# Layer 0 experts with features on partitions and first weights loaded per tile; layer 1's last scatters issued from the experts' part

## The chip, the cores and the metric

The kernel runs on one core of one Trainium2 chip. The metric is the device time of one execution in microseconds (us), the median over the runs. A core has five engines with a sequencer each: PE (TensorE, matmuls; its weight loads are told apart as PEld), DVE (VectorE), ACT (ScalarE), POOL (GpSimd) and SP (SyncE, which here only issues DMA transfers).

## The reference, cut to what matters

x is 16 sequences of 256 tokens with 256 features, float32. Four layers follow one another; each has gated attention and a gated feed-forward part. The change touches two of these parts.

The feed-forward of layer 0 has its own attention and then a mixture of 8 experts, 2 per token:

```python
topw, topi = jax.lax.top_k(probs, TOPK)                 # TOPK = 2 of E = 8
h1 = jnp.einsum('bsd,edf->ebsf', mla_out, w1) + b1[:, None, None, :]   # 256 -> 512
h1 = jax.nn.gelu(h1, approximate=False)
h2 = jnp.einsum('ebsf,efd->ebsd', h1, w2) + b2[:, None, None, :]       # 512 -> 256
moe_out = jnp.einsum('bse,ebsd->bsd', combine, h2)
return hs + 0.3 * moe_out
```

The feed-forward of layer 1 has 64 experts, 8 per token, of 128 places each, and a shared expert through which all tokens go:

```python
x_buf = jnp.zeros((E * C + 1, x.shape[1]), x.dtype).at[idx].set(x[tok])  # the scatter
xb = x_buf[:E * C].reshape(E, C, -1)
g, u = jnp.einsum('ecd,edf->ecf', xb, w_gate), jnp.einsum('ecd,edf->ecf', xb, w_up)
y = jnp.einsum('ecf,efd->ecd', jax.nn.silu(g) * u, w_down)
return routed + shared
```

## The kernel before

The program is a row of blocks. In a block every engine runs its own list of instructions, and they meet only at semaphores. A block ends when all five have come to its end. Between most blocks POOL clears 100 semaphores (`zero_semaphores`, lines 44 to 50).

**Layer 0's experts.** `dispatch_slots` (line 640) sorts the token copies by expert into tiles of 128 rows, 72 tiles in all (`SLOT_TILES`). Its SP list loads all of the experts' weights into SBUF (lines 665 to 672: `b1` broadcast to all partitions, and for 8 experts `w1` and `w2` of 512 KB each), while POOL scatters the tokens' rows `m` to `m_slots` in HBM, 64 indirect transfers (line 745). `experts_of_two` (line 753) then works tile by tile. Tile n belongs to one expert, whose number stands in `tile_expert` and is read into a register of the engine that needs it (`value_load`, lines 832 and 880). SP loads the tile's 128 rows (line 790). In step n of its list PE does, for the tiles as given: the first product (`hidden(n)`, line 809, with the turned rows stationary and 512 columns of `w1` moving, so that the result has tokens on partitions), the transposes of the rows of tile n+1 (`turn_rows`, line 800), four transposes of the gelu's result of tile n-1 (`turn_hidden`, line 818), and the second product of tile n-2 (`outputs`, line 826). DVE copies the turned rows (line 872), adds the bias (line 865) and copies the turned hidden values (line 877). ACT does the gelu on 128x512 (line 906), copies the output out of PSUM (line 912) and issues its store (line 914). Buffers go by pairs: `rows`, `mT`, `pre`, `hid`, `hT`, `y`.

**Layer 1's scatters.** `attention_stage` (line 53) runs layer 1's attention, with the routing of layer 1's experts woven in. For each of the 16 batches DVE works out the places of 2 x 8 x 128 token copies (the last step is line 1118, which raises `slots`), and POOL issues 16 indirect transfers to `x_slots` (`scatter`, lines 1023 to 1033). The last lines of POOL's list (233 and 234) are the two parts of batch 15's scatter. The next block, in `routed_experts` (line 1951), begins with 16 tiles of the shared expert (`HEAD`), which need no scattered row. Its SP list loads the weights of four experts (lines 2042 and 2045), waits for all scatters, and loads the rows `xs` of four experts (line 2051). POOL's first work there is the output of the first routed expert.

## Time and profile before

| | us |
|---|---|
| median of 3 runs | 5300.53 |
| lowest and highest run | 5288.02, 5303.69 |
| the profiled execution, time | 5297.21 |
| the profiled execution, span from first to last instruction | 5295.3 |
| PE busy | 4043.2 (76%) |
| DVE busy | 2997.5 (57%) |
| ACT busy | 2066.8 (39%) |
| POOL busy | 1294.6 (24%) |

The profile is one execution. Its span is 1.9 us shorter than its time. "Busy" counts instructions that compute; register instructions and the issue of DMA transfers are not in it. Matmul records overlap, so PE's records touch one another when it works without a pause. Layer 0's experts lie at 1263.7 to 1568 us, the end of layer 1's attention at 2700 to 2735 us, and layer 1's experts after it.

### The profile page before, as it was taken

Reading aid. Unit: us, or ns where it says so; the run is one execution under the profiler, and the core shown is the slowest. Engines: PE = TensorE matmul, PEld = TensorE weight load, DVE = VectorE, ACT = ScalarE, POOL = GpSimd, SP = SyncE. Lnnn points to the kernel's source line nnn. Section 1 sums busy time; section 2 is a strip of 40 time slices with the busy share of each in tenths; the row PEclk is TensorE's granted clock in tenths of the full one; section 3 lists DMA queues with packets and bytes.
Section 4 is the critical chain, followed back from the end, with each engine's and each line's share of the span. In section 5 each row is a group of like instructions: output and inputs, shape, how many; then the busy total and the mean of one; then the engine's idle time right before and its main releaser. Section 6 shows DMA issues by size and latency. Waiting matters only on the chain. (4 is left out here: it accounts for less than half of the span.)

```text
span 5295.3 us, 85483 instructions
## 1 busy us (share of the span) xinstructions
PE 4043.2 (76%) x24668; PEld 2796.1 (53%) x24669; DVE 2997.5 (57%) x8695; ACT 2066.8 (39%) x4726; POOL 1294.6 (24%) x1681
## 2 busy tenths in 40 slices
PE   5787388854981999999959837778979999967606
PEld 3554255522751666666648725555646666643205
DVE  4666577731333666777743357773136666663685
ACT  2777133411220555555512214443125555532471
POOL 3443111113004033333324424441100000010161
PEclk8999688866995999999979969999989999988858
DMA  5443322222115210000008744341010000010001
GB/s 122 89 91 68 104 51 47 51 102 73 63 60 177 75 48 31 12 10 7 2 24 214 200 126 90 82 86 28 0 32 19 14 16 17 12 54 0 0 0 64
DMA packets 222251, 312.84 MB, mean 59 GB/s; under 512 B 39943, under 2 KB 175455, under 8 KB 213794
## 3 DMA queue, kind: packets, MB, share of 16 engines
q1 hardware_dynamic: 183970, 264.37, 19.1%
q0 software_dynamic: 27648, 36.18, 2.9%
q10 hardware_dynamic: 10368, 9.44, 0.5%
q8 instruction: 84, 1.38, 0.1%
q14 instruction: 181, 1.48, 0.1%
HBM read 190.21 MB, written 138.94 MB: 62 GB/s over the span
## 5 line engine op out<-in xcount | busy, mean ns | idle before, releaser
L1031 POOL DMA_INDIRECT x_slots<-L1fh,L1fslot_of x256 | 252.5, 986 | 78.3 <-issue 78.3
L1319 DVE TENSOR_REDUCE L3nmax<-L3score 128x1 f32<-128x512 f32 x256 | 174.6, 682 | 144.5 <-PE L3score L457 142.8
L1906 PE MATMUL L3fb<-L3fdownT,x 128*128 128x256 f32 x384 | 87.1, 388 | 218.1 <-DVE x L1874 217.8
L1327 ACT ACTIVATE L1prob<-L1score,L1nmax 128x256 f32<-128x256 f32 x512 | 239.1, 477 | 31.8 <-DVE L1nmax L569 18.8
L569 DVE TENSOR_REDUCE L1nmax<-L1score 128x2 f32<-128x512 f32 x256 | 174.8, 683 | 114.2 <-PE L1score L460 93.2
L2540 DVE CUSTOM_DVE_ANT_0 L0masked<-L0score,L0maskrows 128x256 f32<-128x256 f32 x512 | 192.2, 420 | 78.7 <-issue 75.7
L392 ACT COPY L1pT<-L1ptp 128x512 f32<-128x512 f32 x256 | 150.2, 587 | 204.2 <-PE L1ptp L473 195.5
L2545 DVE TENSOR_REDUCE L2nmax<-L2score 128x2 f32<-128x512 f32 x256 | 170.9, 686 | 98.3 <-PE L2score L2733 97.0
L577 PE MATMUL L1work<-L1stream,L1wkv 128*128 128x256 f32 x512 | 125.3, 389 | 128.4 <-DMA L1stream<-in_ctxT 126.0
L392 ACT COPY L3pT<-L3ptp 128x512 f32<-128x512 f32 x256 | 150.2, 587 | 167.5 <-PE L3ptp L473 167.2
L2655 ACT ACTIVATE L0fprobT<-L0ftscore 128x512 f32<-128x512 f32 x256 | 147.5, 602 | 169.2 <-PE L0ftscore L2750 167.7
L2545 DVE TENSOR_REDUCE L0fnmax<-L0fscore 128x2 f32<-128x512 f32 x256 | 173.0, 685 | 59.7 <-PE L0fscore L2733 58.4
L183 POOL TENSOR_TENSOR L3rstd<-L3mv,eps 128x2 f32<-128x2 f32 x48 | 9.3, 195 | 770.8 <-DVE L3mv L248 770.8
L1906 PEld LDWEIGHTS L3fb<-L3fdownT,x 128*128 128x128 f32 x384 | 72.5, 193 | 233.1 <-DVE x L1874 220.8
L473 PE MATMUL L1ptp<-ident,L1prob 128*128 128x128 f32 x1024 | 166.7, 286 | 25.2 <-DVE L1prob L275 24.3
L1324 ACT ACTIVATE L3prob<-L3score,L3nmax 128x512 f32<-128x512 f32 x256 | 177.5, 693 | 19.4 <-DVE L3nmax L1319 17.8
L872 DVE COPY moe0mT<-moe0tp 128x256 f32<-128x256 f32 x72 | 30.6, 425 | 272.5 <-PE moe0tp L800 272.5
L275 DVE TENSOR_SCALAR L1prob<-L1prob,L1rden 128x256 f32<-128x256 f32 x512 | 171.5, 377 | 9.1
L473 PEld LDWEIGHTS L3ptp<-ident,L3prob 128*128 128x128 f32 x1024 | 107.1, 141 | 127.5 <-issue 73.4
L473 PE MATMUL L3ptp<-ident,L3prob 128*128 128x128 f32 x1024 | 167.9, 286 | 7.2 <-DVE L3prob L275 5.7
L2655 ACT ACTIVATE L0probT<-L0tscore 128x512 f32<-128x512 f32 x256 | 152.5, 596 | 50.8 <-PE L0tscore L2750 49.8
L2733 PE MATMUL L2score<-L2ks,L2qs 96*128 96x256 bf16 x512 | 108.6, 298 | 79.0 <-DVE L2nmax L2545 56.3
(523 smaller groups left out, 11090.5 us busy)
## 6 DMA issues: line engine op xcount, KB each, us to landing
L1fwgu<-in_L1fwgu SPq DMA_DIRECT2D x64, 384.0 KB, 4.1
L0ks<-k_parts SPq DMA_DIRECT2D x96, 128.0 KB
L1fwd<-in_L1fwd SPq DMA_DIRECT2D x64, 192.0 KB, 4.2
L2ks<-k_parts SPq DMA_DIRECT2D x96, 128.0 KB
x_slots<-L1empty SPq DMA_DIRECT2D x8, 1344.0 KB, 14.8
L1fxs<-x_slots SPq DMA_DIRECT2D x64, 168.0 KB, 4.6
m_slots<-L0fnothing SPq DMA_DIRECT2D x9, 1024.0 KB, 11.2
moe0rows<-m_slots SPq DMA_DIRECT2D x72, 128.0 KB, 2.0
```

Of the source, the lines that this page charges most:

```text
L275: ins = nc.vector.tensor_scalar(prob[h % 4][:, t * n:(t + 1) * n], prob[h % 4][:, t * n:(t + 1) * n], rden[:, p, t:t + 1], None, ALU.mult)
L392: nc.scalar.copy(pT[p][:, :, :].rearrange("p a b -> p (a b)"), ptp[:, :]).then_inc(S["pT_copied"], 1)
L473: mm = nc.tensor.transpose(ptp[:, to * P:(to + 1) * P], prob[p][:, k * P:(k + 1) * P], keep["ident"][:, :])
L569: return nc.vector.tensor_reduce(nmax[:, p, :], bank[:, :].rearrange("p (t k) -> p t k", t=QT), AX.X, ALU.max, negate=True)
L1031: nc.gpsimd.indirect_dma_start(dram["x_slots"], bass.IndirectOffsetOnAxis(slot_of[par][:, t, k:k + 1], 0), rows[par][:, t, :], None, bound ...
L1319: return nc.vector.tensor_reduce(nmax[:, p, 0:1], bank[:, :], AX.X, ALU.max, negate=True)
L1324: return nc.scalar.activation(prob[:, :], bank[:, :], ACT.Exp, bias=nmax[:, p, 0:1], accum_out=sums[:, p, 0:1])
L1327: ins = nc.scalar.activation(prob[:, t * SEQ:(t + 1) * SEQ], bank[:, t * SEQ:(t + 1) * SEQ], ACT.Exp, bias=nmax[:, p, t:t + 1], accum_out= ...
L1906: mm = nc.tensor.matmul(yp[q % 2][:, 0:D], oq[q % 2][:, k * P:(k + 1) * P], wT["down"][:, k, :], start=(k == 0), stop=(k == FT - 1))
L2540: ins = nc.vector.tensor_tensor_reduce(mask["masked"][h % 2][:, at], score[h % 2][:, at], mask["rows"][:, at], -1.0, FAR, ALU.add, ALU.min ...
L2545: nc.vector.tensor_reduce(nmax[buf][:, :, h], score[h % 2][:, :].rearrange("p (t k) -> p t k", t=QT), AX.X, ALU.max, negate=True).then_inc ...
L2655: nc.scalar.activation(probT[h % (2 * G)][:, :], tscore[h % 2][:, :], ACT.Exp).then_inc(S["exp"], 1)
```

## The change

In layer 0's experts:

- The first product is done the other way round: `w1` is stationary, in 4 x 2 pieces of 128x128, and the 128 turned rows move. The result has features on partitions, so it can be the second product's operand at once. The four transposes of the hidden values and their copy on DVE go.
- The bias is now one number per partition. It goes into the gelu on ACT, which is cut into four instructions of 128x128. DVE fetches the expert's bias, 128x4, into a small tile.
- `w1` is no longer kept in SBUF. SP loads the tile's own 512 KB, with the tile's rows, into one of four buffers, and for that reads the expert's number itself. `rows` has four buffers too.
- The copy of the output moves from ACT to DVE, and the issue of its store from ACT to SP.
- PE's list has one tile less of lead: `outputs` works on tile n-1.

In layer 1 the 16 scatters of batch 15 move from the end of POOL's list in the attention's block to the start of its list in the experts' block.

```diff
@@ attention_stage, POOL
                 route["scatter"](pool, BATCH - 2, 0, 1)
-                route["scatter"](pool, BATCH - 1, 1, 0)
-                route["scatter"](pool, BATCH - 1, 1, 1)
@@ dispatch_slots, SP
                 sp.dma_start(keep["b1"][:, :, :], dram["L0fb1"]).then_inc(S["experts_loaded"], 16)
                 for e in range(E):
-                    for n in ("w1", "w2"):
...
+                    sp.dma_start(keep["w2"][:, e, :].rearrange("p (k f) -> p k f", f=D),
+                                 dram["L0fw2"][e].rearrange("(k p) f -> p k f", p=P)).then_inc(S["experts_loaded"], 16)
@@ experts_of_two, SP
-                        wait(sp, S["turned"], n - 1)
-                        sp.dma_start(rows[par][:, :], dram["m_slots"][bass.ds(n * P, P), :]
-                                     ).then_inc(S["stream"][par], 16)
+                    def load(n, b):
+
+                        wait(sp, S["hidden"], n - 3)
+                        sp.dma_start(rows[b][:, :], dram["m_slots"][bass.ds(n * P, P), :]
+                                     ).then_inc(S["stream"][b], 16)
+                        e = sp.value_load(keep["tile_expert"][0:1, bass.ds(n, 1)], min_val=0, max_val=E - 1)
+                        sp.dma_start(w1[b][:, :, :], dram[L + "w1"][bass.ds(e, 1), :, :].rearrange(
+                            "a (k p) f -> p (a k) f", p=P)).then_inc(S["stream"][b], 16)
+
+                    def store(n, par):
+                        sp.wait_ge(S["copied"], n + 1)
+                        sp.dma_start(dram["m_results"][bass.ds(n * P, P), :], y[par][:, :]
+                                     ).then_inc(S["stored"][par], 16)
+                    for n in range(4):
+                        load(n, n)
+                    store(0, 0)
+                    with sp.Fori(1, SLOT_TILES // 4) as i:
+                        for b in range(4):
+                            load(4 * i + b, b)
+                            store(4 * i + b - 3, 1 - b % 2)
@@ experts_of_two, PE
-                    def turn_rows(n, half, par):
-                        pe.wait_ge(S["stream"][par], 16 * (half + 1))
+                    def turn_rows(n, quarter, b):
+                        pe.wait_ge(S["stream"][b], 32 * (quarter + 1))
...
-                        wait(pe, S["hidden_biased"], n - 1)
-                        for k in range(KT):
-                            mm = nc.tensor.matmul(hp[par][:, :], mT[par][:, k * P:(k + 1) * P],
-                                                  w1[:, bass.ds(e, 1), k * F:(k + 1) * F].rearrange("p a f -> p (a f)"),
-                                                  start=(k == 0), stop=(k == KT - 1))
+                        wait(pe, S["act"], n - 1)
+                        for f in range(FT):
+                            for k in range(KT):
+                                mm = nc.tensor.matmul(hp[par][:, f * P:(f + 1) * P], w1[b][:, k, f * P:(f + 1) * P],
+                                                      mT[par][:, k * P:(k + 1) * P], start=(k == 0), stop=(k == KT - 1))
...
-                    def turn_hidden(n, par):
...
+                    def run(n, quarter, b, more=True, lead=1):
+                        hidden(n, b)
                         if more:
-                            turn_rows(n + 1, half + par, 1 - par)
-                        if lead >= 1:
-                            turn_hidden(n - 1, 1 - par)
-                        if lead >= 2:
-                            outputs(n - 2, par, expert(n - 2))
+                            turn_rows(n + 1, quarter + (b + 1) // 4, (b + 1) % 4)
+                        if lead >= 1:
+                            outputs(n - 1, 1 - b % 2, expert(n - 1))
@@ experts_of_two, DVE
+                    def take_bias(n, par, e):
...
+                        nc.vector.tensor_copy(own_bias[par][:, :], b1[:, bass.ds(e, 1), :].rearrange("p a f -> p (a f)")
+                                              ).then_inc(S["hidden_biased"], 1)
...
+                    def finish(n, half, par, e):
+                        dve.wait_ge(S["y"], n + 1)
+
+                        wait(dve, S["stored"][par], 16 * half)
+                        nc.vector.tensor_copy(y[par][:, :], yp[par][:, :]).then_inc(S["copied"], 1)
...
+                    def run(n, half, par, more=True, lead=1):
+                        take_bias(n, par, expert(n))
+                        if more:
+                            copy_turned(n + 1, 1 - par)
+                        if lead >= 1:
+                            finish(n - 1, half - 1 + par, 1 - par, None)
@@ experts_of_two, ACT
-                        nc.scalar.activation(hid[par][:, :], pre[par][:, :], ACT.Gelu).then_inc(S["act"], 1)
...
+                        for f in range(FT):
+                            ins = nc.scalar.activation(hT[par][:, f * P:(f + 1) * P], hp[par][:, f * P:(f + 1) * P],
+                                                       ACT.Gelu, bias=own_bias[par][:, f:f + 1])
@@ routed_experts, POOL
+                    for t in range(QT):
+                        for k in range(K):
+                            nc.gpsimd.indirect_dma_start(
+                                dram["x_slots"], bass.IndirectOffsetOnAxis(keep["slot_of"][1][:, t, k:k + 1], 0),
+                                keep["rows"][1][:, t, :], None, bounds_check=E * CAP - 1, oob_is_err=False
+                            ).then_inc(S["scattered"][1], 16)
                     by_groups(pool, run)
```

How the order of instructions changes is shown at three places. The rows give the line, the instruction, what it writes and reads, and what it waits for. First PE, in the loop of layer 0's experts: one step up to the start of `outputs`, before.

```order
L809 ISA
L809 MATMUL moe0hp<-moe0w,moe0mT 128x512
L809 ISA
L809 MATMUL moe0hp<-moe0w,moe0mT 128x512
L797 ISA
L800 MATMUL moe0tp<-ident,moe0rows 128x128 x2
L818 MATMUL moe0htp<-ident,moe0hid 128x128 x4
L832 ISA
L832 TENSOR_LOAD tile_expert
```

The same step of PE with the change (`moe0w_1` is one of the four buffers of `w1`):

```order
L815 MATMUL moe0hp<-moe0mT,moe0w_1 128x128 x8
L804 MATMUL moe0tp<-ident,moe0rows 128x128 x2
L829 ISA
L829 TENSOR_LOAD tile_expert
L829 ISA x2
```

Two products of 512 columns have become eight of 128, and the four transposes of `moe0hid` are gone. Then SP in the same loop, before: two tiles.

```order
L790 ISA [waits turned]
L790 DMA moe0rows0<-m_slots 128x256
L790 ISA [waits turned]
L790 DMA moe0rows1<-m_slots 128x256
```

SP with the change, from one tile's load to the next tile's rows:

```order
L776 ISA [waits hidden]
L776 DMA moe0rows0<-m_slots 128x256
L778 ISA
L778 TENSOR_LOAD tile_expert
L778 ISA x2
L779 ISA
L779 DMA moe0w1_0<-in_L0fw1 128x2x512
L783 REGISTER_ALU
L784 ISA [waits copied]
L784 DMA m_results<-moe0y1 128x256
L776 ISA [waits hidden]
L776 DMA moe0rows1<-m_slots 128x256
```

The store's wait for `copied` now stands ahead of the next tile's two loads. Last, POOL from the end of the attention's block of layer 1 to the experts' block, before:

```order
L1031 DMA x_slots<-L1fh,L1fslot_of 8192x336 x10
L1027 TENSOR_TENSOR L1rtick<-eps 128x1 [waits slots,route_tick]
L1031 DMA x_slots<-L1fh,L1fslot_of 8192x336 x16
L149 UNCONDITIONAL_BRANCH
L47 UNCONDITIONAL_BRANCH [waits barrier_Pool_Activation_PE_DVE_SP_gather]
L50 ISA x100
```

POOL with the change:

```order
L1007 DMA x_slots<-L1fh,L1fslot_of 8192x336 x10
L149 UNCONDITIONAL_BRANCH
L47 UNCONDITIONAL_BRANCH [waits barrier_Pool_Activation_PE_DVE_SP_gather]
L50 ISA x100
L46 UNCONDITIONAL_BRANCH
L2133 UNCONDITIONAL_BRANCH [waits barrier_Pool_Activation_PE_DVE_SP_gather]
L2151 DMA x_slots<-L1fh,L1fslot_of 8192x336 x16
```

Batch 15's 16 transfers stand behind the barrier and the 100 clears now. They no longer wait for `slots`, which the barrier covers.

## Rows read from the trace of the kernel before

**Rows 1.** Totals by stretch: busy us and instructions by engine, PE's clock, DMA share, GB/s.
```profile
1170.00:1180.00 10.00, 0.00 (x0) 0.00 (x0) 0.00 (x0) 0.00 (x0) 7.78 (x8) 0.50 1.07 386
1275.00:1560.00 285.00, 285.00 (x1251) 200.38 (x1250) 114.84 (x280) 69.86 (x139) 0.00 (x0) 1.00 0.20 63
2784.00:3022.00 238.00, 230.54 (x1749) 207.93 (x1748) 85.94 (x354) 56.84 (x141) 108.04 (x124) 1.00 0.88 226
700.00:900.00 200.00, 169.69 (x1235) 110.42 (x1234) 146.36 (x477) 79.21 (x170) 37.99 (x94) 0.87 0.21 47
```

**Rows 2.** Timeline of layer 0's experts: start, duration, engine, line, operation, count, [idle before].
```profile
1403.64 0.38 PE L800 MATMUL moe0tp<-ident,moe0rows 128*128 128x128 f32 x2
...
1404.06 0.42 DVE L872 COPY moe0mT<-moe0tp 128x256 f32<-128x256 f32 x1 [2.43 <-PE moe0tp L800]
...
1404.30 1.89 PE L826 MATMUL moe0yp<-moe0w,moe0hT 128*128 x8
...
1406.03 1.88 PE L809 MATMUL moe0hp<-moe0w,moe0mT 128*128 x4
1406.22 0.37 ACT L912 COPY moe0y<-moe0yp 128x256 f32<-128x256 f32 x1 [0.46 <-PE moe0yp L826]
...
1406.76 0.34 ACTq L914 DMA_DIRECT2D m_results<-moe0y  x1
...
1408.40 1.89 PE L826 MATMUL moe0yp<-moe0w,moe0hT 128*128 x8
```

**Rows 3.** Timeline of weight loads, layer 1's router, 64 columns moving.
```profile
2539.92 0.97 PEld L1127 LDWEIGHTS L1work<-L1router,L1rhT 128*128 128x128 f32 x8 [1.31 <-DVE L1hT L1256]
```

**Rows 4.** Timeline of PE, layer 1's shared tiles.
```profile
2777.37 1.04 PE L2106 MATMUL L1feu<-L1fxT,L1fwsgu 128*96 128x128 f32 x8
2778.24 0.38 PE L2088 MATMUL L1fet<-ident,L1fown 128*128 128x128 f32 x2
...
2783.91 0.38 PE L2088 MATMUL L1fet<-ident,L1fxs 128*128 128x128 f32 x2
```

**Rows 5.** Timeline of SP, layer 1's experts: transfers with addresses from a register.
```profile
2905.71 0.33 SPq L2042 DMA_DIRECT2D L1fwgu<-in_L1fwgu  x1
2906.24 0.34 SPq L2045 DMA_DIRECT2D L1fwd<-in_L1fwd  x1
```

**Rows 6.** Timeline of DVE; it reads the expert's number ahead of this copy.
```profile
1276.93 0.42 DVE L872 COPY moe0mT<-moe0tp 128x256 f32<-128x256 f32 x1 [1.17 <-PE moe0tp L800]
```

**Rows 7.** DMA issues: KB each, median us from issue to landing.
```profile
L1fwgu<-in_L1fwgu SPq DMA_DIRECT2D x64, 384.0 KB, 4.1
...
moe0rows<-m_slots SPq DMA_DIRECT2D x72, 128.0 KB, 2.0
...
moe0w<-in_L0fw SPq DMA_DIRECT2D x16, 512.0 KB, 11.0
...
L0cT<-in_ctxT SPq DMA_DIRECT2D x16, 256.0 KB, 2.7
```

**Rows 8.** Timeline of the start of layer 0's experts.
```profile
1263.69 3.16 SPq L790 DMA_DIRECT2D moe0rows<-m_slots  x3
...
1265.80 0.69 PE L800 MATMUL moe0tp<-ident,moe0rows 128*128 128x128 f32 x2 [108.05 <-DMA moe0rows<-m_slots]
```

**Rows 9.** Timeline of the end of layer 1's attention and the next block's start.
```profile
2704.37 0.17 DVE L1118 CAST L1fslot_of<-L1slotf 128x16 uint32<-128x16 f32 x1
...
2705.43 0.99 POOL L1031 DMA_INDIRECT x_slots<-L1fh,L1fslot_of  x1 [0.54 <-issue]
...
2724.61 0.97 POOL L1031 DMA_INDIRECT x_slots<-L1fh,L1fslot_of  x1 [0.30 <-issue]
2735.49 0.34 SPq L2042 DMA_DIRECT2D L1fwgu<-in_L1fwgu  x1
```

**Rows 10.** Timeline of the end of layer 1's feed-forward and the next block.
```profile
3074.67 1.29 DVE L2268 TENSOR_TENSOR x<-x,L1frows 128x512 f32<-128x512 f32 x2
3082.89 0.37 SPq L2371 DMA_DIRECT2D L2wq<-in_L2wq  x1
```

More of the change, by code:

```diff
@@ L794, in _ @@
+                    for n in range(SLOT_TILES - 3, SLOT_TILES):
+                        store(n, n % 2)
+                    for par in range(2):
+                        sp.wait_ge(S["stored"][par], 16 * SLOT_TILES // 2)
                 @block.tensor
                 def _(pe):
-                    def turn_rows(n, half, par):
-                        pe.wait_ge(S["stream"][par], 16 * (half + 1))
+                    def turn_rows(n, quarter, b):
+                        pe.wait_ge(S["stream"][b], 32 * (quarter + 1))
@@ L812, in hidden, with outputs @@
+                        for f in range(FT):
+                            for k in range(KT):
+                                mm = nc.tensor.matmul(hp[par][:, f * P:(f + 1) * P], w1[b][:, k, f * P:(f + 1) * P],
+                                                      mT[par][:, k * P:(k + 1) * P], start=(k == 0), stop=(k == KT - 1))
                         mm.then_inc(S["hidden"], 1)
-                    def turn_hidden(n, par):
+                    def outputs(n, par, e):
                         pe.wait_ge(S["act"], n + 1)
-                        wait(pe, S["raw"], n - 1)
-                        for k in range(FT):
-                            mm = nc.tensor.transpose(htp[par][:, k * P:(k + 1) * P], hid[par][:, k * P:(k + 1) * P],
-                                                     keep["ident"][:, :])
-                        mm.then_inc(S["back"], 1)
@@ L822, in outputs @@
-                    def outputs(n, par, e):
-                        pe.wait_ge(S["raw"], n + 1)
                         wait(pe, S["copied"], n - 1)
@@ L832, in expert @@
                         return pe.value_load(keep["tile_expert"][0:1, bass.ds(n, 1)], min_val=0, max_val=E - 1)
-                    def run(n, half, par, more=True, lead=2):
-                        hidden(n, par, expert(n))
+                    def run(n, quarter, b, more=True, lead=1):
+                        hidden(n, b)
                         if more:
-                            turn_rows(n + 1, half + par, 1 - par)
+                            turn_rows(n + 1, quarter + (b + 1) // 4, (b + 1) % 4)
@@ L839, in run @@
                         if lead >= 1:
-                            turn_hidden(n - 1, 1 - par)
-                        if lead >= 2:
-                            outputs(n - 2, par, expert(n - 2))
+                            outputs(n - 1, 1 - b % 2, expert(n - 1))
                     turn_rows(0, 0, 0)
                     for n in range(4):
+                        run(n, 0, n, lead=n)
+                    with pe.Fori(1, SLOT_TILES // 4 - 1) as i:
+                        for b in range(4):
+                            run(4 * i + b, i + 0, b)
@@ new lines, in _, with copy_turned, expert @@
+                    for b in range(4):
+                        run(SLOT_TILES - 4 + b, SLOT_TILES // 4 - 1, b, more=b < 3)
+                    outputs(SLOT_TILES - 1, 1, expert(SLOT_TILES - 1))
+                @block.vector
+                def _(dve):
+                    def take_bias(n, par, e):
+                        wait(dve, S["act"], n - 1)
+                        wait(dve, S["hidden_biased"], n)
+                        nc.vector.memset(keep["scratch"][:, 0:1], 0.0)
+                        nc.vector.tensor_copy(own_bias[par][:, :], b1[:, bass.ds(e, 1), :].rearrange("p a f -> p (a f)")
+                                              ).then_inc(S["hidden_biased"], 1)
+                    def copy_turned(n, par):
+                        dve.wait_ge(S["turned"], n + 1)
+                        wait(dve, S["hidden"], n - 1)
+                        nc.vector.tensor_copy(mT[par][:, :], tp[:, :]).then_inc(S["turn_copied"], 1)
+                    def finish(n, half, par, e):
+                        dve.wait_ge(S["y"], n + 1)
+                        wait(dve, S["stored"][par], 16 * half)
+                        nc.vector.tensor_copy(y[par][:, :], yp[par][:, :]).then_inc(S["copied"], 1)
+                    def expert(n):
+                        return dve.value_load(keep["tile_expert"][0:1, bass.ds(n, 1)], min_val=0, max_val=E - 1)
+                    def run(n, half, par, more=True, lead=1):
[4 more added lines that the diff above has]
+                            finish(n - 1, half - 1 + par, 1 - par, None)
+                    copy_turned(0, 0)
+                    for n in range(4):
@@ L851, in _ @@
                     run(n + 1, n // 2, 1, more=False)
[L852 to L898 removed]
+                    finish(n + 1, n // 2, 1, None)
                 @block.scalar
@@ L922, in _ @@
                             gelu(2 * i + par, par)
-                            store(2 * i + par - 2, i - 1, par)
-                    for par in range(2):
-                        store(SLOT_TILES - 2 + par, SLOT_TILES // 2 - 1, par)
-                    for par in range(2):
-                        act.wait_ge(S["stored"][par], 16 * SLOT_TILES // 2)
             zero_semaphores(nc, S["all"])
```

88 lines of the change are left out of this document (15 added, 73 removed).

## The prediction

> **What bounds the kernel now.** I read the totals by stretch first, to see which engine is full where the change works. In layer 0's experts PE is busy for 285.0 of 285 us at a clock of 1.00, while DVE has 114.8, ACT 69.9 and the DMA engines a share of 0.20 [rows 1]. So PE sets the pace there, and the other engines' work lies beside it. Then I read the timeline of one tile. The second product of one tile starts at 1404.30 and that of the next at 1408.40, so a tile takes 4.10 us [rows 2]. Of this the second product takes 1.73 (1404.30 to 1406.03), six transposes take 0.66 (1403.64 to 1404.30), that is 0.11 each, and the rest, 1.71, is the first product [rows 2]. Last I read the end of layer 1's attention. DVE ends at 2704.54. POOL then issues 16 scatters, from 2705.43 to 2725.58 with one each 1.28 us, and the next block starts at 2735.49 [rows 9]. PE, DVE and ACT do nothing in these 31 us.
>
> **Layer 0, PE's own work per tile.** The four transposes go: -0.44. The first product changes from 4 records of 512 columns to 16 of 128 columns (a float32 product leaves two records). A record of 128 columns with a 96-wide weight takes 0.109: eight lie between 2777.37 and 2778.24 [rows 4]. Here the weights are 128 wide, which could cost more. But eight 128-wide loads with only 64 columns moving take 0.97 together [rows 3], so 0.12 each at most, with the last one's own length still in it. I take 0.11, the spacing without that length. So it is 16 x 0.11 = 1.76 against 1.71 (1.92 by the upper bound). PE's floor is then 18 x 0.11 + 1.73 = 3.71 us, 0.39 under the 4.10.
>
> **Layer 0, what else each tile needs.** DVE drops the copy of 128x512 and the bias addition, and gets a 128x4 copy and the output's copy of 128x256, 0.42 as the one like it [rows 2]. ACT does four gelus of 128x128, each below the 0.37 of its 128x256 copy [rows 2], so at most 1.5. Both lie under PE's 3.71. DMA moves 128 KB of rows, 128 KB of results and now 512 KB of `w1`. With 1 KB pieces the share of 0.20 at 63 GB/s means 315 GB/s when full, and the weight loads reached 386 [rows 1]: 0.83 + 1.36 = 2.2 us per tile. Throughput holds. The question is when `w1` arrives.
>
> **The chain that I think sets the pace.** SP's list has the store of tile m-3 ahead of the loads of tile m+1, and the store waits for DVE's copy of an output that PE has just finished. I count from the end of `outputs(m-3)` on PE:
>
> - DVE's copy starts 0.03 later, as ACT's does now (record end 1406.19, copy at 1406.22), and takes 0.42. The store is issued 0.17 after it (1406.59 to 1406.76) [rows 2]: at 0.62.
> - The rows' transfer follows its predecessor by 0.53, as two transfers with computed addresses do, and takes 0.33 to issue [rows 5]: 1.15 to 1.48.
> - Reading the expert's number: four register instructions. No row shows their time. Below, it can't be less than one address computation, the 0.19 between two issues [rows 5]. Above, DVE does it in a gap of 1.17 and is ready in time [rows 6]. I take four times 0.19, 0.8, because it is the same kind of instruction. Then 0.19 for the address: `w1` is issued at 2.47.
> - Landing of 512 KB. 256 KB in 1 KB pieces lands in 2.7 [rows 7], of which 0.83 is transfer; with 1.36 instead it is 3.2. The ends are 2.7, and the 4.1 of 384 KB where the DMA engines are 0.88 busy [rows 1, 7]. I take 3.2, since here they will be about half busy. It lands at 5.67.
> - PE starts 0.1 after a landing: 2.11 from issue to first transpose [rows 8] against 2.0 to landing [rows 7]. Transposes 0.22, second product 1.89 to its record's end [rows 2]: 7.88.
>
> This is the end of `outputs(m-1)`, two tiles on. So a tile takes 7.88 / 2 = 3.94 us: more than PE's 3.71, less than today's 4.10. Gain 0.16 x 72 = 11.5 us. With both unknowns at their low ends the chain is shorter than PE's floor; with both high it gives (7.88 + 0.37 + 0.9) / 2 = 4.58.
>
> The Trainium skill (DMA: Bandwidth & Descriptors, Latency and other measured facts) gives `tensor_load`, one of the four register instructions, a floor of about 600 ns. By that my estimate for the four would be about 1.2 us, a tile 4.1 us, and layer 0's experts would gain nothing. No row shows this instruction alone; the gap of 1.17 [rows 6] would just hold such a value.
>
> **Start of the stage.** PE starts 2.11 us after the first issue [rows 8]. It will wait for `w1` too: 0.33 + 0.8 + 0.19 + 3.2 + 0.1 = 4.6. That costs 2.5 us once. The four first tiles' loads of 640 KB each come every 1.7 us at 386 GB/s, faster than PE uses them.
>
> **At nothing.** `w1` and the wide `b1` are no longer loaded in `dispatch_slots`. Those loads lie under POOL's 64 scatters (8 in 10 us, [rows 1]; 80 us in all) and their absence moves nothing. Store and loads now share SP's queue; SP's work for a tile, from the store's issue at 0.62 to the end of `w1`'s at 2.9, is 2.3 us, less than 3.9. Layer 0 in sum: 11.5 - 2.5 = 9.0.
>
> **Layer 1.** The attention's block ends with DVE at 2704.54. Where a block ended with DVE, the next one began 6.93 later (3075.96 to 3082.89, [rows 10]). Here it began 9.91 after POOL's last scatter [rows 9]. By the first the experts' block starts at 2711.5, 24.0 earlier, by the second 21.0. I take 24.0, since POOL's earlier work will be over 5 us before DVE's. The moved scatters take 16 x 1.28 = 20.5 to issue [rows 9] and then some 2 to land, as the rows' transfers do [rows 7], so they are over at 2734. The loads of `xs` queue behind them on SP, and PE wants them with its first routed tile, at 2783.91 [rows 4] less 24, so at 2760. The 16 shared tiles cover it by 20 us or more. POOL's own next work waits for that tile too.
>
> **Sum.** 9.0 + 24.0 = 33.0. The profiled execution took 5297.2 (its span and 1.9 us around it), so 5264. Its time is 3 below the median of 5300.5, and the three runs spread over 16 us. 0.3%, about what a measurement of this kernel can tell from no change, is 16 us.
>
> **The rivals.**
>
> - *PE-bound.* The number is read quicker or `w1` lands in 2.7: then PE's 3.71 holds, 28.1 - 2.5 + 24.0 = 49.6, 5248. For it: the chain is only 0.46 too long over two tiles. Against: both of my values are the likelier ones.
> - *`w1` lands late.* At 4.1, as the nearest size does at its median [rows 7], a tile takes (7.88 + 0.9) / 2 = 4.39. Loss 20.9 + 3.4, which cancels layer 1's gain: 5297. Against: DMA will be half busy, not 0.88.
> - *Slower: one queue.* Rows, `w1` and stores now go through SP's queue alone, and a transfer behind others lands much later: 512 KB took 11.0 at the median while the queue was full [rows 7]. It decides from a landing of 4.5, a tile of 4.6. At 5.0 a tile takes 4.84: 53.3 + 4.3 - 24.0 = 34 slower, 5331. Against: only one tile's transfers are in the queue at a time.
> - *The clock.* PE will pause about 0.5 us in every second tile. In a stretch with PE 85% busy the clock was 0.87, but at 97% it was 1.00 [rows 1]. At 0.87 PE's floor is 4.26: 11.5 + 2.5 lost, 24.0 gained, 5287. The Trainium skill (TensorE: Matmul & The Clock Gate, HAM oscillation) says that waits for DMA in each step of a loop can throttle the clock again and again; the row at 97% speaks for pauses as small as these leaving it alone.
> - *The move in layer 1 only moves the wait,* to the first routed tile: 5288. Only if the scatters took 25 us longer than now.
>
> **How the numbers follow.** Forecast 0.56, with a range of its own of 5251 to 5276 (a tile of 3.75 to 4.10). PE-bound 0.24, late `w1` 0.07, one queue 0.03, clock 0.03, moved wait 0.03. The last 0.04 is for a gain beyond these. Faster: 0.56 + 0.24 + 0.04 = 0.84. Within 0.3%: 0.07 + 0.03 + 0.03 = 0.13. Slower: 0.03. The range takes in the forecast, PE-bound with the runs' spread below it, and the clock: 5240 to 5287.
>
> **What would show it.** Right: tiles every 3.9 us or so, PE idle ahead of the row transposes with the DMA of `w1` as releaser, `w1` landing in about 3.2, DVE's copy to SP's store 0.17, layer 1's experts starting 24 us nearer to DVE's last routing step, and no wait of PE at the first routed tile. PE without idle time at 3.7 per tile would make the chain wrong. A tile over 4.1, a gap of 10 us at layer 1's barrier, or a PE clock under 1.00 in layer 0's experts would make the total wrong.

## The result: 0.36% slower, because the chain through SyncE takes 4.6 us a tile

| | before | after |
|---|---|---|
| median of 19 runs, us | 5291.5 | 5312.8 |
| lowest and highest run, us | 5282.8, 5303.7 | 5299.5, 5318.4 |
| ratio, 95% interval | 1 | 1.0036 [1.0029, 1.0043] |
| span of the profiled execution, us | 5295.3 | 5316.6 |
| read from HBM, MB | 190.2 | 221.7 |

The forecast was 5264 us, with a range of 5240 to 5287. The time is over the range, and the sign was wrong. The two parts of the change went opposite ways, so each is read by itself.

**Layer 0's experts.** The view of a tile's instructions gives the first and the last start of the row transposes. It is the simplest measure of the pace, since there are 72 tiles (144 transposes, so 71 steps from the first to the last). Of the kernel before:

```profile
L800 PE MATMUL moe0tp<-ident,moe0rows x144: 272/273/474, 1265.8 to 1555.5; 128*128 128x128 f32 x144
```

Of the changed kernel:

```profile
L804 PE MATMUL moe0tp<-ident,moe0rows x144: 272/273/476, 1270.0 to 1598.2; 128*128 128x128 f32 x144
```

So 289.7 us before and 328.2 us after, or 4.08 and 4.62 us a tile. The forecast was 3.94. The totals by stretch of after answer to [rows 1] (columns as there):

```profile
1400.00:1500.00 100.00, 88.97 (x570) 77.91 (x568) 23.30 (x87) 24.01 (x84) 0.00 (x0) 1.00 0.55 170
```

PE is no longer full: 89.0 of 100 us, at a clock of 1.00. The 570 records in these 100 us are 21.9 tiles of 26 records (16 of the first product, 2 transposes, 8 of the second product). DMA works at 170 GB/s and a share of 0.55. Now the timeline of two tiles of after (columns as in [rows 2]):

```profile
1399.67 1.99 PE L823 MATMUL moe0yp<-moe0w,moe0hT 128*128 x8 [0.55 <-issue]
1401.50 1.95 PE L815 MATMUL moe0hp<-moe0mT,moe0w 128*128 128x128 f32 x16
1401.79 0.42 DVE L866 COPY moe0y<-moe0yp 128x256 f32<-128x256 f32 x1 [2.21 <-PE moe0yp L823]
1402.39 0.35 SPq L784 DMA_DIRECT2D m_results<-moe0y  x1
1402.96 0.34 SPq L776 DMA_DIRECT2D moe0rows<-m_slots  x1
1403.28 0.38 PE L804 MATMUL moe0tp<-ident,moe0rows 128*128 128x128 f32 x2
...
1404.13 1.99 PE L823 MATMUL moe0yp<-moe0w,moe0hT 128*128 x8 [0.47 <-issue]
1404.14 0.38 SPq L779 DMA_DIRECT2D moe0w<-in_L0fw  x1
...
1407.86 0.44 PE L804 MATMUL moe0tp<-ident,moe0rows 128*128 128x128 f32 x2
...
1408.82 1.99 PE L823 MATMUL moe0yp<-moe0w,moe0hT 128*128 x8 [0.53 <-issue]
```

The chain of the prediction can be followed step by step from the end of one second product at 1401.66. DVE copies at 1401.79, SP issues the store at 1402.39, the rows at 1402.96 and `w1` at 1404.14. PE starts the transposes that wait for this `w1` at 1407.86, 3.72 later, and the second product behind them at 1408.82. That ends at 1410.81, two tiles on: 9.15 us, or 4.57 a tile.

Between the transposes at 1407.86 and the product at 1408.82 lie 0.96 us where the forecast had 0.22. "<-issue" stands beside it: PE waited for nothing that the profile shows. PE's sequencer was busy itself. The view of the line that reads the expert's number shows its register instructions, and when they ran within 1407 to 1410 (count: min/median/max in ns, first and last start in us):

```profile
L829 PEldq TENSOR_LOAD <-tile_expert x1: 307/307/307, 1408.0 to 1408.0; - x1
```

The number is read at 1408.0, after the wait for `w1` had ended at 1407.85. It stands behind that wait in PE's list, and here the sequencer read nothing ahead while it waited. The waits of PE from 1300 to 1550 say the same in sum (us in total, times, longest):

```profile
PEld moe0yp L823 <- issue: 31.9, 50, 0.8
PEld moe0tp L804 <- DMA moe0w<-in_L0fw: 13.7, 25, 1.3
PE moe0yp L823 <- ACT moe0hT L896: 11.1, 21, 0.6
PE moe0tp L804 <- DMA moe0w<-in_L0fw: 8.9, 23, 1.1
PE moe0yp L823 <- issue: 8.8, 21, 0.5
```

The weight loads of the second product stand 31.9 us behind "issue", 50 times in the stretch's 54 tiles. That is more than the 13.7 us for which they stand at the transfer of `w1`. The 11.1 us that are put down to ACT are the same pause: the gelu that is named there is the next tile's, as ACT's gelu at 1403.56 (not among the rows above), where the product that began at 1404.13 needs the one before it. In the run of layer 0's part alone, below, the pace is the same (4.61), but the weight loads of the second product stand behind "issue" only 31 times in 54 tiles, about every second tile. The tile between finds its `w1` already landed, and its product follows the transposes by 0.24:

```profile
1402.11 0.38 PE L806 MATMUL moe0tp<-ident,moe0rows 128*128 128x128 f32 x2
1402.35 1.99 PE L825 MATMUL moe0yp<-moe0w,moe0hT 128*128 x8
```

So the tiles form two interleaved chains, of the odd and of the even tiles, and one of them can set the pace for both, since PE takes the tiles in order. The transfers of after, to be held against [rows 7] (the 80 of `moe0w` are 72 of `w1` and the 8 of `w2`):

```profile
moe0w<-in_L0fw SPq DMA_DIRECT2D x80, 512.0 KB, 3.7
moe0rows<-m_slots SPq DMA_DIRECT2D x72, 128.0 KB, 2.0
m_results<-moe0y SPq DMA_DIRECT2D x72, 128.0 KB, 1.7
```

**The stage's sum.** Its first issue to the next block's first DVE instruction is 312.4 us before (1263.69 to 1576.09) and 351.5 after (1264.84 to 1616.30), so +39.1:

```profile
1264.84 0.34 SPq L776 DMA_DIRECT2D moe0rows<-m_slots  x1
...
1269.96 0.69 PE L804 MATMUL moe0tp<-ident,moe0rows 128*128 128x128 f32 x2 [111.06 <-DMA moe0w<-in_L0fw]
...
1616.30 0.27 DVE L925 TENSOR_SCALAR share<-share 128x32 f32<-128x32 f32 x2 [9.88 <-PEq L46]
```

Of these, 38.5 are the 71 steps, 3.0 the start (PE's first transpose comes 5.12 us after the first issue, where it was 2.11, [rows 8]), and -2.5 the end (18.1 us from the last transpose to the next block, 20.6 before, with one tile less of lead).

**Layer 1.** The same place as [rows 9], after:

```profile
2746.36 0.17 DVE L1094 CAST L1fslot_of<-L1slotf 128x16 uint32<-128x16 f32 x1
2753.80 0.34 SPq L2018 DMA_DIRECT2D L1fwgu<-in_L1fwgu  x1
...
2754.59 0.97 POOL L2151 DMA_INDIRECT x_slots<-L1fh,L1fslot_of  x1 [13.10 <-POOLq L46]
...
2776.91 1.99 SPq L2027 DMA_DIRECT2D L1fxs<-x_slots  x4
...
2801.24 1.04 PE L2082 MATMUL L1feu<-L1fxT,L1fwsgu 128*96 128x128 f32 x8
2802.11 0.38 PE L2064 MATMUL L1fet<-ident,L1fxs 128*128 128x128 f32 x2
```

DVE's last routing step ends at 2746.53, and the next block starts 7.27 us later, where it was 30.95: 23.7 gained (forecast 24.0). The routed rows are issued at 2776.91, once the 16 scatters are over. PE comes to them at 2802.11 without any idle time ahead of it.

So 39.1 - 23.7 = 15.4 of the 21.3 us between the two spans. The other 5.9 lie outside both stages: the first one already starts 1.15 later. In the traces of the runs below its first issue lay anywhere between 1258 and 1267, so I read nothing into them.

### The profile page after: what moved, and what is told of

It reads as the page before. It is cut to its first block and busy times, and to the rows that moved or that the text cites. A ratio compares the mean times of both kernels' runs of the same rounds, so it can differ in the third digit from the quotient of the medians.

```text
span 5316.6 us, 86598 instructions
## 1 busy us (share of the span) xinstructions
PE 4044.0 (76%) x25244; PEld 2849.3 (54%) x25245; DVE 2955.2 (56%) x8695; ACT 2076.6 (39%) x4870; POOL 1297.9 (24%) x1680
## 5 line engine op out<-in xcount | busy, mean ns | idle before, releaser
L1007 POOL DMA_INDIRECT x_slots<-L1fh,L1fslot_of x240 | 236.9, 987 | 73.2 <-issue 73.2
L896 ACT ACTIVATE moe0hT<-moe0hp,moe0own_bias 128x128 f32<-128x128 f32 x288 | 82.3, 368 | 248.1 <-PE moe0hp L815 248.1
L575 PEld LDWEIGHTS L1work<-L1stream,L1wkv 128*128 128x128 f32 x512 | 95.9, 197 | 144.9 <-DMA L1fwsd<-in_L1fwsd 129.1
```

Source lines behind the costliest of these rows:

```text
L575: mm = nc.tensor.matmul(bank[:, i * n:(i + 1) * n], w[:, k, m * P:(m + 1) * P], rhs[:, k, :], start=(k == 0), stop=(k == KT - 1))
L1007: nc.gpsimd.indirect_dma_start(dram["x_slots"], bass.IndirectOffsetOnAxis(slot_of[par][:, t, k:k + 1], 0), rows[par][:, t, :], None, bound ...
```

## The experiments

The theory (A) to test: layer 0's pace is a chain over two tiles through SP (outputs' end, copy, store, rows, number, `w1`, landing, PE's number, second product), 9.15 us long. The rivals: the transfers themselves are the limit (B), or PE is slower in the new form of the product (C). Paces below are read as above, from the view of the tile `moe0tp`. Ratios are to the kernel before, with 95% intervals. They are an estimate over all runs and not the quotient of the two medians, which differs from them by up to 0.0012 and lies inside every interval.

| kernel | us a tile | ratio |
|---|---|---|
| before | 4.08 | 1 |
| after | 4.62 | 1.0036 [1.0029, 1.0043] |
| layer 0's part alone | 4.61 | 1.0072 [1.0052, 1.0091] |
| layer 1's part alone | as before | 0.9951 [0.9931, 0.9970] |
| after, PE's number read ahead of the wait | 4.26 | 0.9983 [0.9970, 0.9995] |
| after, SP's number read ahead of the wait | 4.33 | 1.0009 [0.9999, 1.0019] |
| after, both reads ahead | 4.00 | 0.9954 [0.9940, 0.9968] |
| after, `w1` issued ahead of the rows | 4.57 | 1.0024 [1.0011, 1.0037] |
| after, half of `w1` transferred | 4.12 | 0.9961 [0.9945, 0.9976] |
| after, store one tile later | 3.74 | 0.9915 [0.9888, 0.9941] |
| after, `w1` with a semaphore of its own | 3.81 | 0.9914 [0.9899, 0.9929] |
| after, store issued by ACT | 3.74 | 0.9924 [0.9898, 0.9951] |
| after, later store, PE's read ahead, own semaphore | 3.80 | 0.9916 [0.9902, 0.9929] |

### Each part alone

Layer 0's part alone is after with POOL's scatters back in the attention's block:

```diff
                 route["scatter"](pool, BATCH - 2, 0, 1)
+                route["scatter"](pool, BATCH - 1, 1, 0)
+                route["scatter"](pool, BATCH - 1, 1, 1)
```

> The change to layer 0 alone (layer 1's last 16 scatters are back where they were). Theory A (a chain through SyncE sets layer 0's period: outputs end, copy, store issued, rows issued, w1 issued, w1 landed, and then TensorE's number read for the second product, which stands behind the wait on that landing): 4.62 us a tile as in the changed kernel, layer 0's stage 351 us against 312 before, so the whole kernel is 39 us over the kernel before: ratio 1.007 to 1.008. Rival (the two parts disturb each other, and layer 0 alone costs less): ratio below 1.005.

Layer 1's part alone is before with those two lines taken out and the 16 transfers at the start of the experts' block.

> The moved scatters of layer 1 alone, on the kernel before. From the two traces: the gap between VectorE's last work of the block ahead and the next block's first DMA goes from 31.0 to 7.3 us, and nothing after it waits for the scatters. Expected 23.7 us below the kernel before: ratio 0.9955. Rival (the 16 scatters beside the expert part's start delay it, so that part of the gain is given back later): ratio 0.997 or more.

Measured: medians of 5332.8 and 5269.0 us beside 5292.3 of before, and ratios of 1.0072 and 0.9951. In layer 1's part alone PE again comes to the first routed tile at 2757.93 with no idle time ahead, and the block starts 7.27 us after DVE's last step (2702.11 to 2709.38).

Both as expected. The two add up to 1.0023, with an uncertainty of about 0.003, beside 1.0036 for the whole change: no help or disturbance between the parts shows within the intervals. The change is a gain of 0.5% and a loss of 0.7%.

### The number that PE reads behind the wait

```diff
                         hidden(n, b)
+                        if lead >= 1:
+                            e = expert(n - 1)
                         if more:
                             turn_rows(n + 1, quarter + (b + 1) // 4, (b + 1) % 4)
                         if lead >= 1:
-                            outputs(n - 1, 1 - b % 2, expert(n - 1))
+                            outputs(n - 1, 1 - b % 2, e)
```

> The changed kernel, with TensorE's read of the number for outputs(n-1) ahead of the wait of turn_rows(n+1) on the w1 transfer, not behind it. Theory A: the 0.7 us of the read leaves the chain of two tiles, 9.15 to 8.4 us, so 4.2 us a tile, 30 us less than the changed kernel: ratio to before 0.998. Rival B (transfers: with DMA busy 0.55 at 170 GB/s the landings set the pace and stretch as the rest gets shorter): 4.5 to 4.62 a tile, ratio 1.002 to 1.004. Rival C (TensorE itself is slower with this form of product): no change, 1.004.

Measured: 0.9983, and a pace of 4.26. First the instructions of the tile `moe0tp` in this kernel:

```profile
L804 PE MATMUL moe0tp<-ident,moe0rows x144: 272/273/473, 1266.9 to 1569.2; 128*128 128x128 f32 x144
```

Its timeline, at one tile's transposes and second product:

```profile
1406.93 0.44 PE L804 MATMUL moe0tp<-ident,moe0rows 128*128 128x128 f32 x2 [0.20 <-DMA moe0w<-in_L0fw]
1407.21 1.91 PE L823 MATMUL moe0yp<-moe0w,moe0hT 128*128 x8
```

The only wait of PE from 1300 to 1550:

```profile
PE moe0tp L804 <- DMA moe0w<-in_L0fw: 17.1, 41, 0.8
```

The second product now starts 0.28 us behind the transposes (1406.93 to 1407.21). The waits "<-issue" of PE are gone, and what is left is a wait for `w1`. One read moved up the list, with no work taken out, gave 0.5% of the whole kernel, and 2 x (4.62 - 4.26) = 0.72 us for two tiles: the chain was the limit, and this read was in it. Rivals B and C said little or no change (4.5 us a tile or more), and fall as explanations of the loss.

### The number that SP reads between rows and `w1`

```diff
                         for b in range(4):
-                            load(4 * i + b, b)
-                            store(4 * i + b - 3, 1 - b % 2)
+                            e = number(4 * i + b)
+                            store(4 * i + b - 4, b % 2)
+                            load(4 * i + b, b, e)
```

The order of the transfers is the same; only the read has moved.

> The changed kernel, with SyncE reading the number of tile n ahead of its wait for the copy of tile n-4, not between the rows' issue and w1's. Theory A: the read's 0.8 us leaves the chain (w1 is issued 1.7 instead of 2.5 us behind the outputs' end), 9.15 to 8.35 us for two tiles, 4.2 a tile, 29 us less than the changed kernel: ratio to before 0.998 to 0.999. Rival (w1, issued right behind the rows on the same queue, lands later by what the rows still have to move, as the rows did behind w1 when their order was turned): half of that or less, ratio 1.001 to 1.003.

> The changed kernel with both number reads, SyncE's and TensorE's, ahead of the waits they stood behind. Theory A: the two terms add up, 9.15 - 0.8 - 0.74 = 7.6 us for two tiles, 3.8 a tile, just above TensorE's 3.71: ratio to before 0.992 to 0.994. Rival (the landing stretches as in the other expectation): 4.0 a tile or more, ratio 0.995 or more.

Measured: 1.0009 and 0.9954, paces 4.33 and 4.00. Expected by theory A were 4.2 and 3.8, so both gained less than it said. With SP's read alone the gain is 0.29 us a tile, between theory A's 0.4 and the rival's 0.2 at most. With both reads it is what the rival named, 4.0 a tile and a ratio over 0.995: the landing of `w1` stretches, to 4.0 us there. The timeline of SP in the kernel with its own read ahead:

```profile
1403.14 0.36 SPq L786 DMA_DIRECT2D m_results<-moe0y  x1
1403.69 0.34 SPq L779 DMA_DIRECT2D moe0rows<-m_slots  x1
...
1404.22 0.38 SPq L781 DMA_DIRECT2D moe0w<-in_L0fw  x1
```

And its transfers of `w1`, with the median us to landing:

```profile
moe0w<-in_L0fw SPq DMA_DIRECT2D x80, 512.0 KB, 3.9
```

`w1` follows the rows by 0.53 us now, not by 1.18 (1402.96 to 1404.14 in after). So the read cost 0.65 in the chain, not 0.8. And its landing has become 3.9 from 3.7. 0.65 less 0.2 is 0.45 over two tiles, some 0.2 a tile; measured 0.29. The sign is right; the 0.1 a tile between them isn't explained. A part of the gain is taken back by the longer landing. That `w1` stands closer behind the rows in the queue is a likely reason, not a shown one. The two reads add up: 0.36 and 0.29 a tile alone, 0.62 together.

### Rows or `w1` first

```diff
-                        sp.dma_start(rows[b][:, :], ...
                         e = sp.value_load(keep["tile_expert"][0:1, bass.ds(n, 1)], min_val=0, max_val=E - 1)
                         sp.dma_start(w1[b][:, :, :], ...
+                        sp.dma_start(rows[b][:, :], ...
```

> The changed kernel, with SyncE issuing w1 ahead of the rows in each load. Theory A: the w1 issue moves from 2.48 to 1.95 us behind the outputs' end, and the rows, issued at 2.5 with 2.0 to land, are there first: chain 8.65 us, 4.3 a tile, 18 to 22 us less than the changed kernel, ratio to before 0.999 to 1.000. Rival (transfers of one queue are served in order, so the rows land behind the 512 KB ahead of them, at about 6.2 us as w1 did): no change, ratio 1.003 to 1.004.

Measured: 1.0024, a pace of 4.57: between the two, nearer to the rival. The transfers of this kernel:

```profile
moe0w<-in_L0fw SPq DMA_DIRECT2D x80, 512.0 KB, 3.7
moe0rows<-m_slots SPq DMA_DIRECT2D x72, 128.0 KB, 3.5
```

What PE's transposes waited for, from 1300 to 1500:

```profile
PE moe0tp L804 <- DMA moe0rows<-m_slots: 13.6, 21, 1.0
```

The rows' 128 KB took 3.5 us to land behind the 512 KB, where they take 2.0 ahead of them. PE now waits for the rows. This is what the prediction's rival "one queue" feared, at a smaller price: 1.5 us for a small transfer behind a large one. Whether the order within the queue or the sharing of the DMA engines does it, this run can't tell.

### Half of `w1`

From the fifth tile on only the first half of `w1` is transferred, and the first product takes an old second half.

```diff
-                        sp.dma_start(w1[b][:, :, :], dram[L + "w1"][bass.ds(e, 1), :, :]...
+                        whole = isinstance(n, int) and n < 4
+                        src = dram[L + "w1"][bass.ds(e, 1), :, :] if whole else dram[L + "w1"][bass.ds(e, 1), 0:P, :]
+                        sp.dma_start(w1[b][:, :, :] if whole else w1[b][:, 0:1, :], src...
```

> The changed kernel, but from the fifth tile on only the first half of each tile's w1 (256 KB) is transferred, so the first product uses an old second half. Theory A: the landing falls from 3.7 to about 2.7 us (what 256 KB took elsewhere), the chain from 9.15 to 8.15, 4.1 us a tile, 35 to 40 us less than the changed kernel, ratio to before 0.996 to 0.997. Rival (the landing is no term of the pace: issue and fixed waits are): 4.5 to 4.62 a tile, ratio 1.002 or more.

Measured: 0.9961, a pace of 4.12. The half transfers:

```profile
moe0w<-in_L0fw SPq DMA_DIRECT2D x68, 256.0 KB, 2.6
```

256 KB landed in 2.6, 1.1 less than 512 KB. Two tiles take 2 x (4.62 - 4.12) = 1.0 less. The landing is a term of the chain, nearly one for one.

### A chain over three tiles, or none

Three kernels lengthen the distance over which `w1` has to arrive, in three ways. The store one tile later:

```diff
-                    store(0, 0)
...
-                            store(4 * i + b - 3, 1 - b % 2)
-                    for n in range(SLOT_TILES - 3, SLOT_TILES):
+                            store(4 * i + b - 4, b % 2)
+                    for n in range(SLOT_TILES - 4, SLOT_TILES):
```

> The changed kernel, with each tile's store issued one tile later by SyncE, so that the loads of tile n wait for the copy of tile n-5 and not of n-4. Theory A: the chain now spans three tiles (9.15 / 3 = 3.05 us), TensorE's own work sets the pace, 3.75 to 3.85 us a tile, 55 to 62 us less than the changed kernel: ratio to before 0.992 to 0.994. Rival B (transfers are the limit): 4.4 us or more a tile, ratio 1.001 or more. Rival C (TensorE): no change, 1.004.

A semaphore of its own for `w1`, awaited by the first product and not by the transposes:

```diff
-                            "a (k p) f -> p (a k) f", p=P)).then_inc(S["stream"][b], 16)
+                            "a (k p) f -> p (a k) f", p=P)).then_inc(S["w1_in"][b], 16)
...
-                        pe.wait_ge(S["stream"][b], 32 * (quarter + 1))
+                        pe.wait_ge(S["stream"][b], 16 * (quarter + 1))
...
+                    def hidden(n, quarter, b):
                         par = b % 2
+                        pe.wait_ge(S["w1_in"][b], 16 * (quarter + 1))
```

> The changed kernel, with a semaphore of its own for w1: turn_rows waits for the rows alone, and hidden, 1.9 us of second product later, for w1. Theory A: w1 of tile m+1 lands 6.2 us after the outputs of m-3 end and is needed only behind the outputs of m-1, so the chain allows (6.2 + 1.95 + 0.25 + 1.9) / 3 = 3.4 us a tile and TensorE sets the pace at 3.71, as when the store was issued later: ratio to before 0.991 to 0.993. Rival (the landing itself stretches when more is asked for in a second): 3.9 us or more a tile, ratio 0.995 or more.

The stores issued by ACT again, as before the change, behind the gelu of two tiles on:

```diff
@@ SP
-                            store(4 * i + b - 3, 1 - b % 2)
@@ ACT
                             gelu(2 * i + par, par)
+                            store(2 * i + par - 2, par)
```

> The changed kernel, with the results' stores issued by ScalarE as before the change (the copy stays with VectorE), so that SyncE's loads wait only for the first product of tile n-3. Theory A: the outputs' end and the store leave the chain, w1 has a whole tile more, TensorE sets the pace at 3.71 us a tile: ratio to before 0.991 to 0.993. Rival (ScalarE, waiting for the copy of tile n-2 and issuing ahead of the next gelu, holds the second product up): 3.9 or more a tile, ratio 0.995 or more.

Measured: 0.9915, 0.9914 and 0.9924, the same within their intervals, at paces of 3.74, 3.81 and 3.74. The totals of the first by stretch:

```profile
1400.00:1500.00 100.00, 100.00 (x700) 94.52 (x699) 28.82 (x108) 30.04 (x106) 0.00 (x0) 1.00 0.67 209
```

PE is busy for all 100 us, at 700 records, so 26.9 tiles of 3.71 us. That is the floor that the prediction had worked out from rows of this and other stages. It holds with 512 KB for every tile, at 209 GB/s. So neither the transfers (B) nor a slower PE in the new form of the product (C) explains the 4.62: at 3.71 PE's own work is the limit, and it takes what was forecast. The 0.03 between 3.71 and 3.74 is 2 us over the stage, and the first product alone, which took 3.78 where later ones take 1.95, makes 1.8 of them.

In the kernel with the semaphore of its own PE's first transposes don't wait for `w1`. They start 2.1 us behind the first issue, not 5.3, and the pace, which counts from them, holds the wait for the first `w1` too. From the first issue to the last transposes the three kernels take 270.7, 272.6 and 270.7 us.

### All together

The later store, PE's read ahead of the wait and the semaphore of its own, in one kernel.

> The changed kernel with the store one tile later, the number read ahead of the wait, and w1's own semaphore. Theory A: TensorE's 3.71 us a tile is the floor that the later store alone already reached, so only the start of the stage gains (rows instead of w1 open the first tile, and the first w1 is awaited behind the transposes: under 2 us): ratio to before 0.991 to 0.992. Rival (some wait is still left in the later store's version): below 0.990.

Measured: 0.9916, no better than the later store alone (0.9915). PE's floor is reached by any one of the three ways above. The start gained nothing: from the first issue to the last transposes this kernel takes 271.8 us, the later store alone 270.7 (the pace of 3.80 overstates the difference, as said above). The totals of its start by stretch:

```profile
1266.00:1274.00 8.00, 7.39 (x34) 6.93 (x34) 0.89 (x4) 1.80 (x7) 0.00 (x0) 0.50 0.74 266
```

The same stretch with the later store alone:

```profile
1266.00:1274.00 8.00, 7.48 (x46) 6.88 (x44) 1.10 (x5) 3.57 (x9) 0.00 (x0) 0.76 0.70 231
```

And the timeline of PE in the kernel with all three, at its first two first products:

```profile
1264.73 3.78 PE L815 MATMUL moe0hp<-moe0mT,moe0w 128*128 128x128 f32 x16 [2.53 <-DMA moe0w<-in_L0fw]
1269.55 3.75 PE L815 MATMUL moe0hp<-moe0mT,moe0w 128*128 128x128 f32 x16 [0.61 <-DVE moe0mT L862]
```

With an early start on the rows and a wait for `w1` right behind it, the second first product still ran at 3.75 us, as at half the clock. The granted clock from 1266 to 1274 was 0.50, the 1.2 GHz level, against 0.76 in the later store's kernel, whose second first product took 2.05. PE had stood still for over 100 us ahead of the stage in both. The kernel with only the semaphore of its own shows the same (3.75). But so does the one with `w1` issued ahead of the rows, where the first product follows the transposes without that wait:

```profile
1268.31 3.78 PE L815 MATMUL moe0hp<-moe0mT,moe0w 128*128 128x128 f32 x16 [0.52 <-DVE moe0mT L860]
```

So it isn't shown that the early transposes or the wait behind them held the clock down; why it rose later in these three stays open. The early transposes bought nothing.

The simplest of the versions that reach the floor is after with the later store, an edit of three lines: a median of 5245 us where before has 5292, and a ratio of 0.9915 [0.9888, 0.9941]. It keeps both parts of the change. The others are as fast within their intervals.

## Why the prediction was wrong

- **Layer 1's term was right.** 24.0 forecast, 23.7 in the profile, and the part alone gave 0.9951, or 26 us (23 by the medians). The gap of a block that ends with DVE (7.27, forecast 6.93), the scatters beside the shared tiles and no wait at the first routed tile all came as said.
- **PE's floor was right.** 3.71 by the forecast's sum, 3.71 in the kernels that are bound by it.
- **The clock rival was wrong, with one exception.** The clock of after was 1.00 from 1400 to 1500 with PE 89% busy, and 0.99 from 1300 to 1550. But once, between 1306 and 1311, it did fall to 0.50, the 1.2 GHz level, behind a pause of 1.11 us for `w1` and one of 0.51 for the number:

```profile
1305.23 0.44 PE L804 MATMUL moe0tp<-ident,moe0rows 128*128 128x128 f32 x2 [1.11 <-DMA moe0w<-in_L0fw]
1306.18 3.23 PE L823 MATMUL moe0yp<-moe0w,moe0hT 128*128 x8 [0.51 <-issue]
```

The totals by stretch of that moment:

```profile
1308.00:1310.00 2.00, 2.00 (x8) 1.73 (x7) 0.42 (x1) 0.00 (x0) 0.00 (x0) 0.50 0.05 15
```

That product took 3.23 us instead of 1.99 and the next one 2.42 instead of 1.95, so it cost about 1.7 us in all, 0.02 a tile. The Trainium skill (TensorE: Matmul & The Clock Gate, HAM oscillation) describes such throttling by waits for DMA in each step of a loop. This trace has such waits in many tiles and shows it once.
- **That SP's chain sets the pace was right,** and its first four steps were close: store 0.73 (forecast 0.62), rows 1.30 (1.15), `w1` issued 2.48 (2.47). The last agrees by luck: the number's read cost 0.65, not 0.8, and the steps ahead of it 0.15 more.
- **The step that failed: "transposes 0.22, second product 1.89".** The chain was taken to go from the transposes straight into the second product. PE's own `value_load` for that product stands between them, behind the wait, and is exposed for 0.74 us in the timeline; moving it out of there gave 0.72 for two tiles. The listing of PE's order in this document shows the `TENSOR_LOAD` there. I costed the read on SP, where it was new, and forgot it on PE, where it had been free: before, PE made two such reads a tile (x144 in the view below) and was busy without a pause (285.0 of 285 us), so they lay under its work. The wait for `w1` removed that cover. Moving the read gave 0.5%, more than the whole change lost.
- **The step that was mis-sized: the landing of 512 KB.** 3.2 forecast, 3.7 measured. I had taken the 0.83 us that 256 KB would need at 315 GB/s out of the 2.7 and put in the 1.36 of 512 KB at the 386 GB/s of many loads at once. That gives 0.5 us for the second half, which mixes two rates. In this loop the second half costs 1.1 us (2.6 to 3.7), which is about 240 GB/s.
- **The sum of both:** the landing and the time up to it +0.43, the read +0.74 and 0.10 more for the second product's record make the 1.27 between 7.88 and 9.15. By these two tiles a tile is 0.63 longer, by the pace over all of them 0.68, which is 49 us for 72, and the start 0.5 more. Before, a tile took 4.08 and not 4.10, another 1.4; the end of the stage, left out of the forecast, gave 2.5 back. Gain 9.0 forecast, 39.1 lost: 48.1, as these terms give within 0.5.
- **"No row shows their time" was wrong.** The view of the line in the trace of before shows PE's read of the number, which the timeline leaves out:

```profile
L832 PEldq FUSED_REGOPS  x243: 37/151/165, 1266.4 to 1562.8; - x122
L832 PEldq TENSOR_LOAD <-tile_expert x144: 297/308/561, 1265.8 to 1562.5; - x144
```

One `TENSOR_LOAD` of 0.31, and register operations of at most 0.17. In after the read at 1408.0 has one of 0.04 ahead of it and one of 0.15 behind it, and the whole goes from 1407.9 to 1408.5, some 0.6 us: close to the 0.65 and 0.74 that the runs showed. The floor of about 600 ns for `tensor_load` alone in the Trainium skill (DMA: Bandwidth & Descriptors, Latency and other measured facts) doesn't agree with it: the load alone takes 0.31, and the whole read some 0.6.
- **The range was too narrow at its upper end.** "Both high" gave 4.58 a tile, almost what came. But it was treated as two unknowns that are seldom high together, and what came was one of them half high and a third that had not been listed. A chain of eight steps over an unseen order deserved more than 0.16 outside "faster".

## What to carry to other kernels

A register read that an engine's sequencer does itself cost nothing here while the engine's queue held work (two a tile before the change, with PE busy without a pause), and 0.7 us in the chain once a wait stood ahead of it. So when you put in a new wait, hoist such reads above it. When a loop gets a transfer that must arrive in time, count the chain from the event that frees the issue to the consumer over all engines, and ask first over how many tiles it spans: one more tile of distance here was worth more than any saving inside the chain. And read two parts of one change by two runs, since a gain of 0.5% and a loss of 0.7% look like "almost nothing" together.

## What the runs showed that I had not expected

- Small transfers behind large ones on one queue: the rows' 128 KB landed in 3.5 us behind 512 KB, 2.0 ahead of them.
- Three transfers a tile at the same 209 GB/s land later from two queues (results on ACT's) than from one (the later store): `w1` 4.2 against 4.0, rows 2.9 against 2.4. They are also issued at other moments there, so that the second queue is the cause isn't shown. With one queue the landings also vary: 3.7 and 2.2 with the semaphore of its own, at 212 GB/s. It cost nothing, since a tile's time was to spare.
- A chain over two tiles ties a tile to the one two before it, so neighbours can alternate. With SP's read ahead, the spacings of the second product go 3.82, 4.75, 3.83. One tile's timeline would mislead there, so the pace must be taken over many. The timeline of PE in that kernel:

```profile
1396.69 1.99 PE L825 MATMUL moe0yp<-moe0w,moe0hT 128*128 x8 [0.52 <-issue]
...
1400.51 1.89 PE L825 MATMUL moe0yp<-moe0w,moe0hT 128*128 x8
...
1405.26 1.99 PE L825 MATMUL moe0yp<-moe0w,moe0hT 128*128 x8 [0.50 <-issue]
...
1409.09 1.94 PE L825 MATMUL moe0yp<-moe0w,moe0hT 128*128 x8
```
